# One packed word per pair and per four slots for TensorE's addresses in the gated sums

## The edit

The accumulator's offset and the slot's place in the window, two words for each pair, become one: the offset plus 4096 times the place, the place already scaled to elements. The gather loads 16 words instead of 32. The tile numbers of four slots become one word in base 32, made by VectorE in the earlier items phase, and the spread loads 4 words instead of 16. Each matmul's address is now written as a quotient and a remainder of the word. One row of item words is written to HBM and read back instead of two.

```diff
+PACK = 4
+PLACE = 4096
...
-                dve.tensor_copy(turn_i[:, :], turn_f[:, :])
...
-                dve.tensor_copy(acc_i[:, :], tile[:, :]).then_inc(s_item, 1)
+                steps.done(dve.scalar_tensor_tensor(tile[:, :], turn_f[:, :], float(3 * MSG * PLACE), tile[:, :], ALU.mult, ALU.add))
+                dve.tensor_copy(word_i[:, :], tile[:, :]).then_inc(s_item, 1)
...
+                packed = s.chunk_tile_i[0:1, :].rearrange("a (w k) -> a w k", k=PACK)
+                steps.done(dve.tensor_copy(code[:, :], packed[:, :, PACK - 1]))
+                for k in range(PACK - 2, -1, -1):
+                    steps.done(dve.scalar_tensor_tensor(code[:, :], code[:, :], float(QT), packed[:, :, k], ALU.mult, ALU.add))
+                dve.tensor_copy(s.tile_word[:, :], code[:, :])
...
                 def spread(g, h):
-                    pe.reg_load(s.tile_regs, s.chunk_tile_i[0:1, bass.ds(g * B, B)])
-                    tiles = [pe.snap(r, min_val=0, max_val=TILES - 1) for r in s.tile_regs]
+                    pe.reg_load(s.tile_regs[0:B // PACK], s.tile_word[0:1, bass.ds(g * (B // PACK), B // PACK)])
+                    words = [pe.snap(r, min_val=0, max_val=QT ** PACK - 1) for r in s.tile_regs[0:B // PACK]]
                     pe.wait_ge(s_turned, g + 1)
                     for n in range(2):
                         pe.wait_ge(s_mixed, g * 2 + (n + 1))
                         for u in range(8):
+                            j, f = divmod(n * 8 + u, PACK)
+                            tile = ((words[j] // QT ** f) % QT).with_bounds(min_val=0, max_val=TILES - 1)
                             for k in range(3):
-                                last = pe.matmul(h_ps[n][:, u, 0:F], turned[h][:, n * 8 + u, :], s.h3[:, bass.ds(tiles[n * 8 + u], 1), k, :],
+                                last = pe.matmul(h_ps[n][:, u, 0:F], turned[h][:, n * 8 + u, :], s.h3[:, bass.ds(tile, 1), k, :],
                                                  start=k == 0, stop=k == 2)
                         last.then_inc(s_node, 1)

                 def gather(n, h, turn):
-                    pe.reg_load(s.tile_regs, s.item_acc[0:1, bass.ds(n * B, B)])
-                    at = [pe.snap(r, min_val=0, max_val=5 * ACC - 2 * MSG) for r in s.tile_regs]
-                    pe.reg_load(s.turn_regs, s.item_turn[0:1, bass.ds(n * B, B)])
-                    turns = [pe.snap(r, min_val=0, max_val=B - 1) for r in s.turn_regs]
+                    pe.reg_load(s.tile_regs, s.item_word[0:1, bass.ds(n * B, B)])
+                    words = [pe.snap(r, min_val=0, max_val=PLACE * PLACE - 1) for r in s.tile_regs]
                     pe.wait_ge(s_win[h], turn * 16 + 16)
                     pe.wait_ge(s_onehot, n + 1)
+                    of = window[h][:, :, :, :].rearrange("p b n f -> p (b n f)")
                     for u in range(B):
-                        of = window[h][:, bass.ds(turns[u], 1), :, :].rearrange("p b n f -> p (b n f)")
-                        pe.matmul(flat[:, bass.ds(at[u], 2 * MSG)], onehot[h][:, :, u], of[:, 0:2 * MSG], start=False, stop=False, skip_group_check=True)
-                        last = pe.matmul(flat[:, bass.ds(at[u] + MSG, MSG)], onehot[h][:, :, u], of[:, 2 * MSG:], start=False, stop=False, skip_group_check=True)
+                        at = (words[u] % PLACE).with_bounds(min_val=0, max_val=5 * ACC - 2 * MSG)
+                        turned_at = (words[u] // PLACE).with_bounds(min_val=0, max_val=(B - 1) * 3 * MSG)
+                        pe.matmul(flat[:, bass.ds(at, 2 * MSG)], onehot[h][:, :, u], of[:, bass.ds(turned_at, 2 * MSG)], start=False, stop=False, skip_group_check=True)
+                        last = pe.matmul(flat[:, bass.ds(at + MSG, MSG)], onehot[h][:, :, u], of[:, bass.ds(turned_at + 2 * MSG, MSG)], start=False, stop=False, skip_group_check=True)
                     last.then_inc(s_added, 1)
```

More of the change, by code:

```diff
@@ L556, in sort_phase @@
         turn_f = sb("item_turn_f", [BLOCKS, B])
-        turn_i = sb("item_turn_i", [BLOCKS, B], I32)
-        acc_i = sb("item_acc_i", [BLOCKS, B], I32)
+        word_i = sb("item_word_i", [BLOCKS, B], I32)
         window = sb("item_window_f", [BLOCKS, 1])
@@ L608, in _ @@
                 sp.dma_start(blocks(d.item_away), away_b[:, :]).then_inc(s_item_out, 16)
-                sp.dma_start(blocks(d.item_turn), turn_i[:, :]).then_inc(s_item_out, 16)
-                sp.dma_start(blocks(d.item_acc), acc_i[:, :]).then_inc(s_item_out, 16)
+                sp.dma_start(blocks(d.item_word), word_i[:, :]).then_inc(s_item_out, 16)
                 sp.dma_start(column(d.item_window), window_i[:, :]).then_inc(s_item_out, 16)
-                sp.wait_ge(s_item_out, 80)
+                sp.wait_ge(s_item_out, 64)
             @block.tensor
@@ L1079, in items_phase @@
         pick = sb("pick", [P, SLOT_BLOCKS, ITEMS], BF16)
+        code = sb("code", [1, SLOTS // PACK])
         field_ps = [ctx.enter_context(nc.psum_tensor(f"items_ps{n}", [P, 4, P], F32)) for n in range(2)]
@@ L1091, in _ @@
                 sp.dma_start(away[:, :], row_of(d.item_away)).then_inc(s_load, 16)
-                sp.dma_start(s.item_turn[:, :], row_of(d.item_turn)).then_inc(s_back, 16)
-                sp.dma_start(s.item_acc[:, :], row_of(d.item_acc)).then_inc(s_back, 16)
+                sp.dma_start(s.item_word[:, :], row_of(d.item_word)).then_inc(s_back, 16)
                 sp.dma_start(s.item_window[:, :], row_of(d.item_window)).then_inc(s_back, 16)
-                sp.wait_ge(s_back, 48)
+                sp.wait_ge(s_back, 32)
                 sp.wait_ge(s_copied, SLOT_BLOCKS)
@@ L1666, in build @@
         d.item_away = dram("item_away_rows", (ITEMS,), BF16)
-        d.item_turn = dram("item_turn_rows", (ITEMS,), I32)
-        d.item_acc = dram("item_acc_rows", (ITEMS,), I32)
+        d.item_word = dram("item_word_rows", (ITEMS,), I32)
         d.item_window = dram("item_window_rows", (BLOCKS,), I32)
@@ L1692, in build @@
         s.tile_regs = [nc.tensor.alloc_register(f"tile{n}") for n in range(H * G)]
-        s.turn_regs = [nc.tensor.alloc_register(f"turn{n}") for n in range(B)]
         s.window_reg = nc.sync.alloc_register("window")
@@ L1720, in build @@
         s.edge = sb("edge", [P, SLOTS, META])
-        s.item_turn = sb("item_turn", [1, ITEMS], I32)
-        s.item_acc = sb("item_acc", [1, ITEMS], I32)
+        s.item_word = sb("item_word", [1, ITEMS], I32)
+        s.tile_word = sb("tile_word", [1, SLOTS // PACK], I32)
         s.item_window = sb("item_window", [1, BLOCKS], I32)
```

## The program it belongs to

```python
gate = silu(edge_attr @ W1.T + b1) @ W2.T + b2 + adapt_logit
msg = gate * h[dst] * (cw * node_mult[dst])[:, None]
agg = segment_sum(msg, src, num_segments=N)
tot = segment_sum(node_mult[dst], src, num_segments=N)
agg = agg / clip(tot, 1e-08, None)[:, None]
x = h + agg          # then a layer norm, scale and shift
```

## Baseline

| | before |
|---|---|
| median of 3 runs | 7093.44 us |
| the profiled execution: its time, its span | 7100.33 us, 7098.5 us |
| TensorE matmul, busy | 4295.2 us (61%) |
| TensorE weight load, busy | 3657.6 us (52%) |
| VectorE, busy | 3081.5 us (43%) |
| GpSimd, busy | 4260.5 us (60%) |
| the spread's 2,496 matmuls | 219 ns each, at 4791.7 to 5625.9 us |
| the gather's first matmuls (1,440) | 300 ns each, at 4847.2 to 5996.1 us |
| TensorE's granted clock, 5000 to 5996 us | 0.50 of full speed (1.2 GHz) |
| share of the DMA engines busy, 5000 to 5500 us | 0.45 |

### One profiled run, no edit

How to read it: one execution, slowest core, us unless ns; L and a number is a source line. 1 busy time by engine, 2 the same in 40 slices (tenths; PEclk the granted TensorE clock), 3 DMA queues, 4 the chain that set the end, 5 groups by cost and what they waited for, 6 DMA issues and landing times. The chain is left out here.

```text
span 7098.5 us, 95387 instructions
## 1 busy us (share of the span) xinstructions
PE 4295.2 (61%) x21707; PEld 3657.6 (52%) x21713; DVE 3081.5 (43%) x8742; ACT 760.5 (11%) x1705; POOL 4260.5 (60%) x4362
## 2 busy tenths in 40 slices
PE   3465666455555677777767777766666654333333
PEld 1343444344444577777646676655555554333333
DVE  5565666555555455555425555552222212222222
ACT  2222222000000111111110000001111000000000
POOL 0577777777777577777507777753222100777776
PEclk9766666555555555555555555555555555555555
DMA  6111111321111211111211111124444321111112
GB/s 167 35 38 38 38 38 39 46 44 39 39 39 39 31 38 38 38 38 37 32 40 20 20 20 20 20 21 133 129 131 123 107 71 55 39 39 39 39 39 37
DMA packets 490705, 360.86 MB, mean 51 GB/s; under 512 B 378243, under 2 KB 421118, under 8 KB 490421
## 3 DMA queue, kind: packets, MB, share of 16 engines
q0 software_dynamic: 132672, 166.85, 12.3%
q1 hardware_dynamic: 354545, 192.05, 10.5%
q10 hardware_dynamic: 3460, 1.63, 0.1%
HBM read 273.28 MB, written 86.95 MB: 51 GB/s over the span
## 5 line engine op out<-in xcount | busy, mean ns | idle before, releaser
L922 POOL DMA_INDIRECT sum_rows<-table,sum_stage x2496 | 2417.9, 969 | 1222.8 <-issue 688.1
L1048 PE MATMUL sum_acc<-sum_scaled,sum_onehot 128*128 128x48 f32 (+1 forms) x3328 | 806.4, 417 | 910.6 <-DVE sum_scaled L966 910.6
L1048 PEld LDWEIGHTS sum_acc<-sum_scaled,sum_onehot 128*128 128x128 f32 x3328 | 741.4, 328 | 1004.0 <-issue 1004.0
L1048 PE MATMUL sum_acc<-sum_rows,sum_onehot 128*128 128x49 f32 x3328 | 806.3, 417 | 685.5 <-DMA sum_rows<-table,sum_stage 685.4
L1048 PEld LDWEIGHTS sum_acc<-sum_rows,sum_onehot 128*128 128x128 f32 x3328 | 741.3, 328 | 821.7 <-issue 821.7
L922 POOL DMA_INDIRECT sum_rows<-table_r,sum_stage x832 | 790.5, 950 | 467.4 <-issue 252.8
L808 POOL DMA_INDIRECT sorted<-edge,at x816 | 796.0, 975 | 279.3 <-issue 255.1
L937 DVE TENSOR_SCALAR sum_onehot<-iota,edge 128x128 f32<-128x128 f32 x3328 | 769.0, 309 | 144.5 <-DVE edge_top L960 59.9
L1243 PE MATMUL gated_acc<-gated_window,gated_onehot 128*128 x1440 | 430.9, 300 | 313.2 <-issue 313.2
L890 ACT CAST sum_stage<-edge 128x4 int32 (+1 forms) x832 | 162.6, 197 | 3535.9 <-PE sum_acc L1048 3435.3
L1019 PE MATMUL sum_side<-max_rows,ident 128*128 x1664 | 424.8, 437 | 0.0
(11 more groups left out here) (340 smaller groups left out, 5443.3 us busy)
## 6 DMA issues: line engine op xcount, KB each, us to landing
gated_window<-parts SPq DMA_DIRECT2D x90, 588.0 KB
sum_rows<-table,sum_stage POOLq DMA_INDIRECT x2496
parts<-gated_parts SPq DMA_DIRECT2D x52, 588.0 KB
gated_lanes<-lane_rows SPq DMA_DIRECT2D x52, 512.0 KB
sorted<-sentinel SPq DMA_DIRECT2D x32, 728.0 KB, 13.3
gated_gate<-sorted SPq DMA_DIRECT2D x52, 384.0 KB, 5.6
attr<-in_edge_attr_dram SPq DMA_DIRECT2D x100, 160.0 KB
sum_rows<-table_r,sum_stage POOLq DMA_INDIRECT x832
```

The costliest lines, as they stand in the source:

```text
L922: pool.indirect_dma_start(rows[h][:, u, :], None, table, bass.IndirectOffsetOnAxis(ap=stage[h][:, u:u + 1], axis=0)).then_inc(s_rows[h], 16)
L1048: last = pe.matmul(acc[:, bass.ds(tiles[u], 1), 0:used], onehot[h][:, u, :], scaled[h][:, u, 0:used], start=False, stop=False, skip_group_ ...
```

## On the chip

Run time stayed within half a per cent, down by 0.2%.

The kernel now takes 7080.40 us (median of 13 runs, 7077.91 to 7084.61) against 7093.44 us for the kernel before on the same chip (13 runs): a ratio of 0.998, 95% interval 0.9972 to 0.9989. So the change saves 13 us, where the forecast was 51 us.

What follows compares the result with a forecast made beforehand. TensorE, waiting for its own instruction queue, was taken to set the pace in the gated sums. 182 us removed less 131 us added saves 51 us, so 7042 us, range 6970 to 7110 us.

Steps and rivals of the forecast that it cites:

- Where TensorE is bound: In the gated sums TensorE sets the pace and waits for its own instruction queue: 1.73 us before the spread, 3.32 before the gather.
- What is removed: Register loads and copies ahead of the matmuls: 1.02 us in each of 52 spreads, 1.43 us in each of 90 gathers, 182 us.
- What is added: Division and remainder in the matmuls' register instructions: about 20 ns on 2,496 spread matmuls, 28 ns on 2,880 gather matmuls, 131 us.
- The way to the other side: An operation costs about 20 ns, so 5,376 matmuls pay 40 ns each, 215 us: 7126 us; chance of slower 0.15.
- slack in the queue: If TensorE's queue has slack after all to hide the added register work, the time falls towards 6920 us; no separate chance.
- no other loop takes over: The round of the gated sums stays near 16 us, so another loop was not expected to take over.

## Looking back

### Why the prediction was right in direction and wrong in size

**Main cause.** The loads became as cheap as forecast, but unpacking the words gave nearly all of it back: a quotient or a remainder among TensorE's register operations costs about 50 ns, some 39 ns more than an addition or multiplication in its place (103 against 65 ns with one of them, 152 against 74 ns with two), and these instructions stand in the queue that sets the distance between the matmuls. Replacing only the quotients and remainders by as many additions and multiplications (so that nothing is unpacked), with the same short loads and as many matmuls, took the kernel to 6951.46 us, a ratio to the kernel before of 0.9791, where the change has 0.998: some 134 us lie between them. The two operations cost somewhat more than that, since the four-word load happened to be slower in that run and TensorE waited about 21 us longer ahead of its spreads.

**Where TensorE is bound: right.** The prediction said that TensorE waits for its own instruction queue and for nothing else. The idle time ahead of the gather's and the spread's matmuls fell by 180 us on the page, and no other wait took its place. In a run whose formula gave four slots the same address, 36 of the spread's 48 register instructions were absent, and its matmuls passed in 2.28 us in place of 7.57 us, at the same granted clock of 0.50 (1.2 GHz): the queue, not the array, spaced them. The start-to-start distance was then (2.28 - 0.215)/47 = 44 ns, where the kernel before had (6.30 - 0.219)/47 = 129 ns. The Trainium skill ("TensorE: Matmul & The Clock Gate", section "Wait — 56ns, not 53.3ns?") says that back-to-back matmuls of N columns start N / 1.2 GHz apart at the low clock; for 48 columns that would be an estimate of 40 ns, and the 44 ns lie a tenth above it. The Trainium skill ("Perfetto Trace Analysis", section "Sequencer Loop") describes one loop for each engine that reads the next instruction, pushes engine instructions into a queue and executes control instructions in microcode. The rows here fit such a loop: 78 ns less in a register instruction came back as 76 ns less for each pair (1.22 us for 16 pairs).

**What is removed: right.** The forecast was 1.02 us for a spread and 1.43 us for a gather, 182 us in all. The idle time ahead of a spread fell by about 1.0 us and ahead of a gather by 1.5 us, together 189 us. (The 180 us of the page are less because the page after also counts gaps inside the spreads.)

**What is added: the step that failed.** The prediction read the 46 ns instruction as two operations and the 69 ns one as four, and put every added operation at about 12 ns, on every matmul: 20 ns for the spread's 2,496, 28 ns for the gather's 2,880, 131 us. In the compiled program the two hold three and five operations, four ordinary ones take 65 ns and six take 74 ns, so an ordinary operation does cost some 10 to 20 ns. But the added ones were not ordinary: one of them takes the spread's instruction from 46 to 103 ns, two take it to 150 ns, and in the gather two take it from 69 to 152 ns. Against that, they run once for a slot or pair and not on every matmul, which the prediction had also missed. The two errors pull opposite ways, so the right direction is in part luck: 83 ns more on each of the gather's 2,880 matmuls would alone have been 239 us. The measured cost is 7.57 - 6.30 = 1.27 us for a spread (66 us on 52) and 1.22 us for a gather (a gather without a spread beside it took 8.30 us in place of 8.61 us although it waited 1.53 us less; 110 us on 90). That is 176 us, and not 131 us. Taken from the 189 us of waiting that went away, it leaves 13 us, the 13 us measured. Where the work fell matters too: packing the gather alone takes 31 us off, since a whole load of 16 words goes for two slow operations a pair; packing the spread alone costs 15 us, since 12 words less can't pay for six slow operations on each word of four slots.

**The way to the other side.** The prediction saw the danger in operations at 20 ns each, 7126 us. It looked at the right place, and the price was higher still for these operations, though on half of the gather's matmuls and a third of the spread's. The other way out that it named, slack in the queue and a time near 6920 us, is not there: the matmuls moved apart by nearly the whole length of the added register work. That no other loop takes over in the changed kernel was right as well; such a loop exists, but showed only where the rounds had shrunk to 14 us, and TensorE waited 4.5 us for VectorE in each.

### What to carry to other kernels

Before data is packed to save register loads, look at the register instructions ahead of the engine's own work: if their length is part of the distance between matmuls, every operation added there is paid as often as it runs, at a price that depends on its kind. Price it from a row that holds that kind of operation, or write the packing so that only additions and multiplications are left for the queue. All divisors here are powers of two (32, 1024, 32768 and 4096), so a shift and a mask would give the same numbers; no run tried them. And look for address arithmetic that neighbouring matmuls can share: without the register instructions of three slots in four, the spread's 48 matmuls passed in 2.28 us, where the changed kernel took 7.57 us.

### What the runs showed of the hardware that was not expected

- A fused register instruction on TensorE's queue took 46 ns with three additions and multiplications and 74 ns with six, but 103 ns with one quotient or remainder among four operations (65 ns with four ordinary ones) and about 150 ns with both among five (74 ns with five ordinary ones).
- The four-word load lasted 337 ns at the median in the changed kernel (331 to 1301), and 796 ns (331 to 1148) in the run that differed from it mainly in the kind of register operations. Why is open.
- TensorE's granted clock stayed at 0.50 (1.2 GHz) through the gated sums in every one of these kernels, whether the spread's matmuls started 129 ns or 44 ns apart.
